# An attention layer with its feed-forward part: the per-token work after the attention is moved from a stage of its own into the attention of the next block

### Which function is being tuned?

```python
# S = 2048 tokens, C = 128, H = 16 heads of 8
scores = (Q @ K.T + u @ K.T + rel_shift(Q @ r.T + v @ r.T)) / sqrt(8)
out = softmax(scores) @ V                        # per head
x = layernorm(x + out @ Wo + bo)
def fp4_quant_dequant(x):                        # blocks of 16 along the last dim
    scale = max(max(abs(xb)) / 6, 1e-12)
    return GRID[searchsorted(MID, abs(xb / scale))] * sign(xb) * scale
def fp4_linear(x, w):
    return fp4_quant_dequant(x) @ fp4_quant_dequant(w).T
h = silu(fp4_linear(x, w_gate)) * fp4_linear(x, w_up)      # 352 wide
x = layernorm(x + fp4_linear(h, w_down))
```

### Which lines change?

`finish` is gone. Its steps for a block of 512 queries get places in the turns of the next block's 16 units (a place is one turn, nine to a unit); those of the last block stay behind the attention, in the order of `LAST`. The small matmuls and transposes of these steps take turns in the ring of the three banks that the score pieces use, and ScalarE copies their results out. The elementwise chains (mean, sums, norms, the product with silu, the FP4 quantization) run on GpSimd for blocks 0 to 2 and on VectorE for the last. VectorE keeps the block maxima, the scales and the mean and variance (now by `bn_stats`). Silu becomes tanh and products, the weights' quantization goes to GpSimd in the first units, and the buffers of exponentials go from 10 to 8.

```diff
-ETS = 10
+ETS = 8
...
+    PLACES = {("values", 0): -88, ("values", 1): -52, ("values", 2): -16, ("shifts", 0): 0, ("ez", 0): 1,
+              ("next", 0): 2, ("next", 2): 3, ("values", 3): 20, ("den", 0): 22, ("rden", 0): 23, ("mean", 0): 24,
+              ("mean", 2): 25, ("mean_T", 0): 28, ("wo", 0): 30, ("sum1", 0): 32, ("sum1", 2): 33,
+              ("stats1", 0): 35, ("stats1", 1): 36, ("stats1", 2): 37, ("stats1", 3): 38, ("rstd1", 0): 39,
+              ("norm1", 0): 40, ("norm1", 2): 41, ("x_parts", 0): 44, ("x_scale", 0): 46,
+              ("xq", 0): 47, ("xq", 2): 51, ("xq_T", 0): 61}
+    PLACES.update({("gate", y): 63 + 2 * y for y in range(TILES)})
+    PLACES.update({("up", y): 64 + 2 * y for y in range(TILES)})
+    PLACES.update({("hid", y): 66 + 2 * y for y in range(TILES)})
+    PLACES.update({("h_parts", 0): 72, ("h_scale", 0): 74, ("h_parts", 2): 78, ("h_scale", 2): 80})
+    PLACES.update({("hq", y): 76 + 7 * y for y in range(TILES)})
+    PLACES.update({("hq_T", y): 87 + 7 * y for y in range(TILES)})
+    PLACES.update({("down", y): 89 + 7 * y for y in range(TILES)})
+    PLACES.update({("sum2", y): 91 + 7 * y for y in range(TILES)})
+    PLACES.update({("stats2", y): 93 + 7 * y for y in range(TILES)})
+    PLACES.update({("rstd2", 0): 116, ("norm2", 0): 117, ("norm2", 2): 118})
...
+    for b in range(NQ):
+        for name, place in PLACES.items():
+            if b < NQ - 1 or place < 0:
+                AT.setdefault(divmod((EXTRA + 1) * H * (b + 1) + place, EXTRA + 1), []).append((name, b))
...
+    LAST = [(key, NQ - 1) for name in order for key in PLACES if key[0] == name and PLACES[key] >= 0]
+    LAST += [((name, y), NQ - 1) for name, y in
+             (("gate", 0), ("up", 0), ("gate", 1), ("hid", 0), ("up", 1), ("gate", 2), ("hid", 1), ("h_parts", 0),
...
+        def quantize(eng, dst, m, s, width, side, first, ready, count, total):
+            before = last_fp4["dve" if eng is nc.vector else "pool"]
+            if before:
+                eng.wait_ge(*before[-1])
+            before.append((ready, total))
+            blk = slice(first, first + width // BLK)
+            a_, low, c_ = q_a[:, 0:width], q_low[:, 0:width], q_c[:, 0:width]
+            link(eng, eng.tensor_tensor(blocks(a_), blocks(m), wide(inv[:, side, blk], BLK), ALU.mult))
+            eng.tensor_scalar(low, a_, 1.0, HALF_GRID, ALU.min, ALU.add)
+            eng.tensor_scalar(c_, a_, 1.0, MIDS_C, ALU.max, ALU.mult)
+            link(eng, eng.tensor_scalar(a_, a_, 1.0, None, ALU.max))
+            link(eng, eng.tensor_tensor(a_, c_, a_, ALU.subtract))
+            eng.tensor_tensor(a_, c_, a_, ALU.subtract)
+            link(eng, eng.tensor_scalar(low, low, HALF_GRID + 1, None, ALU.subtract))
+            link(eng, eng.tensor_tensor(a_, a_, low, ALU.add))
+            link(eng, eng.tensor_tensor(blocks(c_), blocks(s), wide(scl[:, side, blk], BLK), ALU.mult))
+            eng.tensor_tensor(dst, a_, c_, ALU.mult).then_inc(ready, count)
...
+            elif name == "hid":
+                g = y % 2
+                eng.wait_ge(piece_taken, ring[("up", y), b] + 1)
+                link(eng, eng.tensor_scalar(tanh[:, g, :], tanh[:, g, :], 1.0, 0.5, ALU.add, ALU.mult))
+                link(eng, eng.tensor_tensor(gate[:, g, :], gate[:, g, :], tanh[:, g, :], ALU.mult))
+                eng.tensor_tensor(hid[:, cols(y, 1, INNER)], gate[:, g, :], up[:, g, :], ALU.mult).then_inc(hid_done, 1)
...
+                        for key, b in AT.get((u, i), []):
+                            stage(key, b)
...
+                        act.activation(tanh[:, y % 2, :], o[:, 0:INNER], ACT.Tanh, scale=0.5)
+                        act.copy(gate[:, y % 2, :], o[:, 0:INNER]).then_inc(piece_taken, 1)
+                    elif name == "up":
+                        act.copy(up[:, y % 2, :], o[:, 0:INNER]).then_inc(piece_taken, 1)
...
+                def scales(m, width, side, ready):
+                    blk = slice(0, width // BLK)
+                    link(dve, dve.tensor_reduce(top[:, side, blk], blocks(m), AX.X, ALU.max))
+                    link(dve, dve.tensor_scalar(scl[:, side, blk], top[:, side, blk], 1.0 / 6.0, 1e-12,
+                                                ALU.mult, ALU.max))
+                    link(dve, dve.reciprocal(inv[:, side, blk], scl[:, side, blk]))
+                    dve.tensor_scalar(inv[:, side, blk], inv[:, side, blk], TIE_DOWN, None, ALU.mult) \
+                        .then_inc(ready, 1)
...
+                for key, b in LAST:
+                    stage(key, b)
+                    if key in (("mean", 0), ("sum1", 0), ("norm1", 0), ("norm2", 0)) or key[0] == "xq" and key[1] == 0:
+                        elementwise(dve, (key[0], 0), b, TILES)
+                    elif key[0] in ("hid", "sum2"):
+                        elementwise(dve, key, b, 1)
+                    elif key[0] == "hq":
+                        elementwise(dve, key, b, 2)
...
+                    elif b < NQ - 1:
+                        n = 1 if name in ("hid", "hq", "sum2") else 2
+                        elementwise(pool, key, b, n)
...
-    until_finish.close()
-    finish(nc, ctx, a, out, banks, eye32, nat, mx, nshift, xb, o_raw, wguT, wdT)
```

More of the change, by code:

```diff
@@ L96, in wide @@
     return ap.rearrange("p (n o) -> p n o", o=1).to_broadcast([shape[0], shape[1], n])
[L99 to L133, removed]
 def load_stack(sp, part_k, part_q, u, qst, kst, loaded):
@@ L413, in attention @@
     w_in = sem("w_in")
-    w_mag_done = sem("w_mag_done")
-    w_sgn_done = sem("w_sgn_done")
+    w_parts = sem("w_parts")
+    w_top = sem("w_top")
     w_scaled = sem("w_scaled")
-    w_signed = sem("w_signed")
     w_quant = sem("w_quant")
-    w_T = sem("w_T")
-    w_chain = sem("w_chain")
+    wo_in = sem("wo_in")
+    half_set = sem("half_set")
+    zs_done = sem("zs_done")
+    ez_done = sem("ez_done")
+    zv_done = sem("zv_done")
+    den_done = sem("den_done")
+    rden_done = sem("rden_done")
+    att_done = sem("att_done")
+    sum_done = [sem(f"sum_done{n}") for n in range(2)]
+    stats_done = [sem(f"stats_done{n}") for n in range(2)]
+    rstd_done = [sem(f"rstd_done{n}") for n in range(2)]
+    norm_done = [sem(f"norm_done{n}") for n in range(2)]
+    x_parts = sem("x_parts")
+    x_scaled = sem("x_scaled")
+    xq_done = sem("xq_done")
+    hid_done = sem("hid_done")
+    h_parts = sem("h_parts")
+    h_scaled = sem("h_scaled")
+    hq_done = sem("hq_done")
+    stored = sem("stored")
+    dve_chain = sem("dve_chain")
+    pool_chain = sem("pool_chain")
     v_zero = sem("v_zero")
@@ new lines, in attention, with shifting @@
+    BANK_STAGES = ("values", "mean_T", "wo", "xq_T", "gate", "up", "hq_T", "down", "w_T")
+    ring = {}
+    def shifting(u, i):
+        return (0 < u < UNITS and i == SHIFT_AT) or (u == UNITS and i == 0)
+    for u in range(UNITS + 2):
+        for i in range(EXTRA + 1):
+            if shifting(u, i):
+                ring["shift", u - 1] = len(ring)
+            for key, b in AT.get((u, i), []):
+                if key[0] in BANK_STAGES:
+                    ring[key, b] = len(ring)
+            for n in range(pieces_by(u, i - 1) if i else pieces_by(u - 1, EXTRA), pieces_by(u, i)):
+                ring["score", n] = len(ring)
@@ new lines, in attention @@
+        y2 = sb("y2", [128, TILES * C], F32, att)
+        yo = sb("yo", [128, TILES * C], F32, att)
+        top = sb("top", [128, 2, 72], F32, att)
+        scl = sb("scl", [128, 2, 72], F32, att)
+        inv = sb("inv", [128, 2, 72], F32, att)
+        six = sb("six", [128, 6], F32, att)
+        stats = [sb(f"stats{n}", [128, TILES, 2], F32, att) for n in range(2)]
+        rstd = [sb(f"rstd{n}", [128, TILES], F32, att) for n in range(2)]
+        q_a = sb("q_a", [128, PAIR], F32, att)
+        q_low = sb("q_low", [128, PAIR], F32, att)
@@ new lines, in tiles, with cols, link @@
+        def tiles(ap):
+            return ap.rearrange("p (t c) -> p t c", c=C)
+        def cols(y, n, width):
+            return slice(width * y, width * (y + n))
+        done = {"dve": 0, "pool": 0}
+        def link(eng, ins):
+            on_dve = eng is nc.vector
+            name, chain = ("dve", dve_chain) if on_dve else ("pool", pool_chain)
+            done[name] += 1
+            ins.then_inc(chain, 1)
+            eng.wait_ge(chain, done[name])
+        last_fp4 = {"dve": [], "pool": []}
@@ new lines, in elementwise @@
+        def elementwise(eng, key, b, n):
+            name, y = key
+            t = slice(TILES * b + y, TILES * b + y + n)
+            c = cols(y, n, C)
+            if name == "mean":
+                eng.wait_ge(rden_done, b + 1)
+                eng.wait_ge(zv_done, TILES * (b + 1))
+                link(eng, eng.tensor_tensor(zv[:, y:y + n], zv[:, y:y + n], o_nat[:, b % 2, y:y + n, :, 0:DK], ALU.add))
+                eng.tensor_tensor(att_sb[:, c].rearrange("p (t h d) -> p t h d", t=n, h=H), zv[:, y:y + n],
```

(140 more changed lines are left out.)

589 lines of the change are left out of this document (172 added, 417 removed).

### What did one profiled run look like?

The page is one execution under the profiler, slowest core; times in us unless marked ns, Lnnn a source line. Parts: engine busy times, 40 slices in busy tenths (PEclk is TensorE's granted clock), DMA queues, the critical chain, the costliest instruction groups (busy, mean ns, idle before and its releaser), DMA issues. The chain is left out here.

```text
span 999.7 us, 50105 instructions
## 1 busy us (share of the span) xinstructions
PE 847.4 (85%) x21425; PEld 636.6 (64%) x21425; DVE 810.9 (81%) x1225; ACT 740.2 (74%) x1374; POOL 289.5 (29%) x1002
## 2 busy tenths in 40 slices
PE   4759999999999999999999999999999973453252
PEld 2416777777777777777777777777777753242242
DVE  4358989889898889898888988898988935689784
ACT  4517989889898989898888989898989852332321
POOL 3362233322232322223233323223322241112211
PEclk9758999999999999999999999999999987675775
DMA  9731112221122211122211122222122000000000
GB/s 241 214 94 50 53 51 58 58 60 54 52 54 56 63 56 55 52 56 58 61 54 53 52 56 61 57 57 53 52 55 63 13 6 0 1 0 0 12 10 21
DMA packets 38970, 54.23 MB, mean 54 GB/s; under 512 B 8921, under 2 KB 30361, under 8 KB 38553
## 3 DMA queue, kind: packets, MB, share of 16 engines
q1 hardware_dynamic: 35840, 48.86, 17.6%
q10 hardware_dynamic: 2912, 2.19, 0.9%
HBM read 44.98 MB, written 5.77 MB: 51 GB/s over the span
## 5 line engine op out<-in xcount | busy, mean ns | idle before, releaser
L647 ACT ACTIVATE et<-banks 128x512 f32<-128x512 f32 x1088 | 645.5, 599 | 79.2 <-PE banks L575 30.4
L575 PE MATMUL banks<-qst,kst 98*32 98x512 bf16 (+3 forms) x4864 | 423.0, 347 | 0.3 <-DMA qst<-shT 0.3
L700 DVE CUSTOM_DVE_ANT_0 masked_scores<-banks,strip 128x1024 bf16<-128x1024 f32 x272 | 333.1, 1225 | 58.0 <-PE banks L528 37.2
L601 PE MATMUL banks<-et,vst 128*32 128x128 f32 x8704 | 349.5, 272 | 7.8 <-ACT o_raw L659 5.5
L705 DVE TENSOR_REDUCE mx<-banks 128x1 f32<-128x1024 f32 x240 | 293.9, 1225 | 34.6 <-PE banks L522 15.3
L601 PEld LDWEIGHTS banks<-et,vst 128*32 128x32 f32 x8704 | 260.6, 109 | 66.9 <-ACT et L647 15.2
L522 PE MATMUL banks<-kst,qst 96*32 96x512 bf16 (+13 forms) x2560 | 189.6, 341 | 13.2 <-DMA qst<-parts_q 7.2
L528 PE MATMUL banks<-kst,qst 96*32 96x512 bf16 (+11 forms) x2496 | 193.5, 348 | 2.4 <-DVE mx L711 2.0
L575 PEld LDWEIGHTS banks<-qst,kst 98*32 98x32 bf16 x4864 | 161.1, 96 | 34.2 <-ACT et L647 2.6
L522 PEld LDWEIGHTS banks<-kst,qst 96*32 96x32 bf16 x2560 | 78.1, 97 | 53.5 <-issue 30.7
L528 PEld LDWEIGHTS banks<-kst,qst 96*32 96x32 bf16 x2496 | 79.0, 98 | 35.8 <-DVE mx L705 3.3
(11 more groups left out here) (141 smaller groups left out, 745.5 us busy)
## 6 DMA issues: line engine op xcount, KB each, us to landing
kst<-parts_k SPq DMA_DIRECT2D x128, 96.0 KB
kst<-parts_k SPq DMA_DIRECT2D x128, 64.0 KB
qst<-parts_q SPq DMA_DIRECT2D x128, 48.0 KB
kst<-parts_k SPq DMA_DIRECT2D x128, 32.0 KB
qst<-parts_q SPq DMA_DIRECT2D x128, 32.0 KB
parts_q<-prt SPq DMA_DIRECT2D x21, 128.0 KB, 4.7
turn_sb<-turn SPq DMA_DIRECT2D x8, 256.0 KB, 8.0
qst<-parts_q SPq DMA_DIRECT2D x128, 16.0 KB
```

The costliest lines, as they stand in the source:

```text
L575: ins = pe.matmul(o[32 * g:32 * g + 32, cols], kst[0:STACK_ROWS, r, v, j], qst[0:STACK_ROWS, r, v, cols], start=(cols.start == 0), stop=(c ...
L601: ins = pe.matmul(pv_bank[32 * x:32 * x + 32, out_cols], vst[:, u % 3, jb, :], et[:, g, 128 * x:128 * x + 128], start=(p == 0), stop=(p == T),
L647: act.activation(et[:, n % ETS, :], piece(m), ACT.Exp, scale=SCALE).then_inc(piece_taken, 1)
L700: dve.tensor_tensor_reduce(out=masked_scores[:, e % SLOTS, :], in0=slot(e), in1=strip[:, at:at + 1024], scale=1.0, scalar=-3.0e38, op0=ALU ...
```

### How long did it take before?

| | |
|---|---|
| median of 3 runs | 1003.53 us (1002.67 to 1005.93) |
| the profiled execution, its own time | 1001.47 us |
| its span in the profile | 999.7 us |
| busy over the span: PE, DVE, ACT, POOL | 847.4, 810.9, 740.2, 289.5 us |
| exponentials (L647) | 1088 of 599 ns on ACT |
| row maxima (L700, L705) | 272 and 240 of 1225 ns on DVE |
| product with V (L601) | 8704 records of 272 ns on PE, in 300 to 700 us with 3.3 us of idle time before them |

### Faster or slower?

Run time went up by 10.4%.

The change made the kernel slower: 1109.66 us (median of four runs, 1103.04 to 1110.59) against 1003.1 us, a ratio of 1.1042 with a 95% interval of 1.0994 to 1.109. The profiled execution has a span of 1107.7 us, against 999.7 us.

A forecast was written before the change was run, and what follows sets the result against it. The prediction took TensorE to set the attention's pace (busy 196.7 of 200 us). Sum: 1003.5 - 106 at the end + 36 for TensorE's share + 30 for stalls, about 964 us, 80% between 922 and 1002 us.

The forecast's parts named there:

- What leaves the end: 106 us: Stage behind the attention: three of four blocks' share goes, one block stays at 78 us, so 106 us leave.
- TensorE's share in the attention: 36 us: Attention: the moved steps add about 12 us a block at full clock, 36 us for three, all paid.
- Stalls of 10 us a block, 30 us in all: Attention: masks behind GpSimd's 7 us chunks, some six 1.5 us waits a block, plus shorter VectorE and ScalarE stalls; 30 us.
- The prediction's own way to a slower kernel: Attention: most GpSimd chunks hold masks and matmuls 3 to 5 us, some 45 us a block; about 1035 us; slower 0.10.

### Why was the prediction wrong?

The main cause of the measured outcome: GpSimd's FP4 chunks, ten operations in a row and 10.6 us long, stand in its program order in front of the masks that TensorE's next product needs. With nine of each chunk's ten operations left out the kernel took 993.9 us, 115.7 less than the 1109.7 of the changed kernel; the same chunks alone, added to the kernel before on a scratch tile, cost 123.8 us; and with their operations put one by one between the masks, at places further apart, they cost 26.4 us there, and took the changed kernel to 1022.6 us, where the places alone left it at 1108.8.

- *What leaves the end: 106 us.* Right, and a little more: the stage behind the attention fell from 184.1 to 67.9 us, 116.2 us. The prediction had taken the one block that stays as 78 us.
- *TensorE's share in the attention: 36 us.* Mis-sized. In units 17 to 32 (a unit is one head of a block of queries), with nine operations of each chunk left out, TensorE is busy for 203.7 us at a clock of 0.99, against 181.4 us in the kernel before: 22 us a block, not 12. The step scaled the last stage's busy time of 74.9 us by its mean clock of 0.66; unscaled it gives 18.7 us a block. The gate and up records have a mean of 541 ns in the attention's units, against 538 ns in the last stage before, and did not shrink; those of the down product went from 371 to 300 ns with the chunks cut. In the units of gate and up (23, 39 and 55) the kernel with its chunks cut had a clock of 0.95, 0.89 and 0.93 and takes 21.4, 24.7 and 24.4 us against 11.3 before, TensorE's work and waits of up to 2.3 us for ScalarE, which waits in turn for GpSimd's product to free a buffer.
- *Stalls of 10 us a block, 30 us in all.* This is the step that failed most. The mechanism was the right one: a mask queues behind a chunk of GpSimd's, the product with V needs that mask some 2.5 us after the scores, and TensorE waits for the excess. The size was not. The prediction halved the 1386 ns of one product of 704 columns, which made a chunk of ten operations 7 us, and it took six waits of 1.5 us a block, though 7 less 2.5 is 4.5. A chunk took 10.6 us: its six operations on two tiles take 5.3 us and not 4.2 (0.79 to 0.94 us each), and its four tensor_scalar operations 5.0 and not 2.8 (1.09 to 1.40 us each). TensorE waited for masks 19 times, 86.9 us. Two of these waits, 10.7 us with the longest of 8.8, are behind chunks of the weights; the other 17 took 4.5 us in the mean and up to 8.3. With the slower clock that came with the waits, the chunks cost 115.3 us of the attention, 38 a block.
- *What the sum left out: the clock.* While TensorE waited 8.32 us for a mask its granted clock went down to 0.70 in that stretch of ten microseconds, and the next ten had 0.78. The price is seen from the first row maxima to the last: with nine of each chunk's ten operations left out, the same 20725 matmul records have 75.8 us less idle time between them and take 38.0 us less themselves, at a clock of 0.98 in place of 0.93. The idle chunks in the kernel before cost 86.5 us of waits and 36.5 us of slower matmuls. The Trainium skill describes this in "TensorE: Matmul & The Clock Gate", section "HAM oscillation — how this bites in real kernels": waits for DMA between bursts of matmuls let the clock fall back, so that the next burst starts at half rate. The trace agrees for waits on a mask, with the 0.70 and 0.78 above.
- *What the sum left out: the weights.* Their quantization moved into units 2 to 7, in whole chunks on GpSimd too; these units take 93.3 us against 68.7, 24.6 us more. The trace shows the same form there: TensorE waits 15.1 us for masks behind these chunks, up to 8.8 us at a time, and its matmuls take 76.4 us in place of 68.1. No run took the weights' chunks out alone.
- *The prediction's own way to a slower kernel:* most chunks hold back masks for 3 to 5 us, 45 us a block, and the kernel ends at 1035 us, with a chance of 10% for any slower kernel. It was the right mechanism and still too mild, as the attention grew by 224.2 us, 75 a block. Its sum holds only if the 45 us are all that a block adds (1003.5 - 106 + 135 = 1032.5); put in place of the 10 us of stalls, beside TensorE's 36 us, they give 1068.5.

So of the 224.2 us that the attention grew, 115.3 are the FP4 chunks, 24.6 the units of the weights, and the other 84 us the steps of three blocks themselves, 28 us each, most of it TensorE's work. The change also cut the buffers of exponentials from 10 to 8, and no run tells what that costs within the 84 us; the chunks' price does not hang on it, as they cost 123.8 us in the kernel before, with 10 buffers. Against a gain of 116.2 us at the end, the steps alone would by this sum have left a profit of some 32 us, an estimate. Measured, with the weights' chunks still whole, it was some 7 us (single runs of 993.9 and 1001.2 us), in a kernel that leaves nine of ten operations of each chunk out. No run that does all the work was faster than the kernel before: the best, with the chunks between the masks, took 1022.6 us.

### What carries over to other kernels?

Idle time of an engine is room only for work that is shorter than the slack of what stands behind it in that engine's program order: GpSimd was 70% idle, and the same 180 operations cost 123.8 us in rows of ten and 26.4 us one by one, at places further apart (in the changed kernel the places alone gave nothing). Price a moved chain by the longest uninterrupted piece against the consumer's lag, not by its share of the idle time, and add the clock that TensorE loses in each wait. A faster engine alone need not help: with the chains on VectorE, in chunks of 4.9 us, TensorE waited for row maxima in place of masks, and the kernel still took 1072.4 us.

### What did the runs show of the hardware?

GpSimd's tensor_scalar depends on its operations. On 352 columns of f32 these are groups of the changed kernel from 580 to 732 us:

```profile
L577 POOL TENSOR_SCALAR q_low<-q_a 128x352 f32<-128x352 f32 x4 | 5.6, 1400 | 0.3
...
L579 POOL TENSOR_SCALAR q_a<-q_a 128x352 f32<-128x352 f32 x4 | 4.4, 1090 | 0.0
L580 POOL TENSOR_TENSOR q_a<-q_c,q_a 128x352 f32<-128x352 f32 x4 | 3.7, 935 | 0.3
...
L582 POOL TENSOR_SCALAR q_low<-q_low 128x352 f32<-128x352 f32 x4 | 4.4, 1096 | 0.0
...
L622 POOL TENSOR_SCALAR tanh<-tanh 128x352 f32<-128x352 f32 x4 | 1.9, 484 | 0.0
L623 POOL TENSOR_TENSOR gate<-gate,tanh 128x352 f32<-128x352 f32 x4 | 3.7, 932 | 0.3
```

Minimum and add took 1400 ns, maximum alone 1090 ns, subtraction alone 1096 ns, a difference or a product of two tiles 935 and 932 ns, and add and multiply 484 ns. Why the add and multiply is so much shorter than a subtraction alone, no run shows. On VectorE minimum and add took less than the product. These are the kernel with the chains there, from 300 to 950 us:

```profile
L624 DVE TENSOR_TENSOR gate<-gate,tanh 128x352 f32<-128x352 f32 x12 | 6.3, 526 | 0.4
...
L623 DVE TENSOR_SCALAR tanh<-tanh 128x352 f32<-128x352 f32 x12 | 5.3, 444 | 0.0
...
L578 DVE TENSOR_SCALAR q_low<-q_a 128x352 f32<-128x352 f32 x12 | 4.4, 364 | 0.4
```

The Trainium skill's "GPSIMD Engine Reference", section "4.1 Engine selection", says that GpSimd is about half as fast as VectorE with two inputs and nearly at line rate with one. For two inputs the rows come near it (932 ns against 526 ns for the product of gate and tanh); for one input they agree with add and multiply alone (484 against 444 ns), and minimum and add took 3.8 times as long as on VectorE, so here the measurement decides.
